# Score products of the second attention on 32 rows instead of 128, and a new order of steps

### What is the reference?

```
x = x + L0_xattn(layernorm(x), ctx, ...)     # 16 heads of 16, relative positions 16 to either side
x = x + L0_ffn(layernorm(x), ...)            # 4 experts, 256 -> 1024 -> 256, router takes one a token
# the second attention, where the change acts:
q = (query @ Wq.T).reshape(B, q_len, H, dk).transpose(0, 2, 1, 3)    # H = 16, dk = 16
k = (key @ Wk.T).reshape(B, k_len, H, dk).transpose(0, 2, 1, 3)
scores = jnp.einsum('bhqd,bhkd->bhqk', q, k) / jnp.sqrt(jnp.float32(dk))
scores = jnp.where(causal, NEG_INF, scores)
attn = jax.nn.softmax(scores, axis=-1)
out = jnp.einsum('bhqk,bhkd->bhqd', attn, v)  ... @ Wout.T + b_out
x = x + L1_ffn(layernorm(x), weight)         # rounded activations times ternary weights
```

### Which lines change?

The keys of the second attention stay in their compact form, 128 partitions by two halves. A score product takes the 32 partitions that hold its head and the neighbour's, of the queries and of the keys, so its contraction runs over 32 rows; both products of a pair use the same 32 rows, and the next pair the next 32. The four transfers that spread the keys, the zeroing of their target and the waits on them are gone. The table of the order is new: `values1`, `weigh 0` and several `probs_T` come later, the first attention's scores sooner, `b1` and the first `up` steps later, and scores 16 to 20 ahead of `down 2`. The first attention's products stay as they were.

```diff
--- before.py
+++ after.py
@@ -111,40 +111,43 @@
     scores 2
     scores 3
     scores 4, probs_T 0
-    scores 5, probs_T 1, values1 0, sums 0
+    scores 5, sums 0, probs_T 1
     scores 6
     scores 7, probs_T 2, probs_T 3
     scores 8
     scores 9, inverse 0
-    scores 10, probs_T 4, probs_T 5
+    scores 10
     scores 11
-    scores 12
-    scores 13, weigh 0, unload 0, probs_T 6, probs_T 7
-    scores 14, weigh 1, band_T 0, sums 1, unload 1, sums 2, inverse 1
-    scores 15, b1 0, probs_T 8, probs_T 9, sums 3, rel_v 0, probs_T 10, probs_T 11, out0 0
-    weigh 2, ffn_stats 0, inverse 2, probs_T 12, unload 2, ffn_in 0, probs_T 13, router 0, probs_T 14
-    probs_T 15, experts 0, weigh 3, inverse 3, up 0, up 1, unload 3, band_T 1, gelu 0
-    up 2, rel_v 1, up 3, out0 1, up 4, ffn_stats 1, up 5, ffn_in 1, up 6
-    router 1, up 7, experts 1, down 0, down 1, up 8, up 9, ffn_out 0, l1_stats 0
-    gelu 1, up 10, gelu 2, up 11, l1_in 0, up 12, l1_q 0, up 13
+    scores 12, probs_T 4
+    scores 13, probs_T 5
+    scores 14
+    scores 15, weigh 0, sums 1, probs_T 6, probs_T 7, values1 0, unload 0, inverse 1, probs_T 8
+    weigh 1, band_T 0, probs_T 9, unload 1, sums 2, probs_T 10, rel_v 0, sums 3, probs_T 11
+    inverse 2, out0 0, probs_T 12, ffn_stats 0, probs_T 13, weigh 2, ffn_in 0, unload 2, probs_T 14
+    probs_T 15, router 0, inverse 3, weigh 3, band_T 1, unload 3, experts 0, rel_v 1, up 0
+    up 1, out0 1, up 2, ffn_stats 1, up 3, up 4, up 5, ffn_in 1, up 6
+    router 1, up 7, experts 1, ffn_out 0, down 0, down 1, up 8, up 9, l1_stats 0
+    up 10, up 11, gelu 0, gelu 1, gelu 2, l1_in 0, b1 0, up 12, l1_q 0
+    up 13
     scores 16
-    scores 17, up 14, up 15, down 2, gelu 3
-    scores 18, down 3, probs_T 16, ffn_out 1, probs_T 17
-    scores 19, l1_stats 1, probs_T 18
-    scores 20
-    scores 21, probs_T 19
-    scores 22, weigh 4, l1_in 1, sums 4
-    scores 23, inverse 4, probs_T 20, l1_q 1, probs_T 21, probs_T 22, unload 4, sums 5
-    scores 24, probs_T 23
+    scores 17
+    scores 18, up 14, gelu 3, up 15
+    scores 19
+    scores 20, probs_T 16, down 2, down 3, probs_T 17, sums 4, ffn_out 1
+    scores 21, probs_T 18, l1_stats 1, probs_T 19
+    scores 22
+    scores 23, inverse 4, probs_T 20, weigh 4, probs_T 21, l1_in 1, sums 5, unload 4, probs_T 22
+    l1_q 1, probs_T 23, inverse 5
+    scores 24
     scores 25
-    scores 26
-    scores 27, inverse 5
-    scores 28, probs_T 24, weigh 5, probs_T 25, unload 5, sums 6
+    scores 26, weigh 5
+    scores 27, unload 5
+    scores 28, probs_T 24, sums 6, probs_T 25
     scores 29
-    scores 30
-    scores 31, probs_T 26, probs_T 27, out1 0, inverse 6, probs_T 28, x3_stats 0, probs_T 29, weigh 6
-    sums 7, unload 6, probs_T 30, quantise 0, probs_T 31, inverse 7, unload 7, weigh 7, out1 1
-    x3_stats 1, bit 0, quantise 1, bit 1, finish 0, finish 1
+    scores 30, out1 0, probs_T 26, probs_T 27
+    scores 31, inverse 6, x3_stats 0, sums 7, unload 6, quantise 0, probs_T 28, weigh 6, probs_T 29
+    probs_T 30, probs_T 31, inverse 7, unload 7, weigh 7, out1 1, bit 0, x3_stats 1, quantise 1
+    finish 0, bit 1, finish 1
 """
 ORDER = [(step, int(n)) for step, n in (entry.split() for entry in ORDER_TABLE.replace("\n", ",").split(",") if entry.strip())]
 
@@ -240,7 +243,7 @@
         oh_T = w0_flat[:, 4096 + C * P:4096 + (C + 1) * P].bitcast(BF16).rearrange("p (t s) -> p t s", t=T)
 
         k0 = sb("k0", [P, RG, G, S])
-        k1 = sb("k1", [P, RG, C, S])
+        k1 = sb("k1", [P, C, S])
         v0 = sb("v0", [P, T, H, ROWS])
         v1 = sb("v1", [P, T, H, ROWS])
         q_plain, XT = chunks(start_mem[:, 0:C * S]), chunks(start_mem[:, C * S:])
@@ -266,7 +269,6 @@
         X, XN, X1, FN, Y, X2, N2 = [tokens(n) for n in ("X", "XN", "X1", "FN", "Y", "X2", "N2")]
         XB, XG, FB, XB2, X3 = X, X1, FN, X2, Y
         o_ext = [o_ext0[:, :, :], XN[:, :, :].rearrange("p t (g q) -> p (t g) q", q=P)]
-        k1_plain = N2
         bd, mx_clip, mx_cut = Y[:, 0, :], Y[:, 1, :], X2[:, 0, 0:ROWS]
         wk0_plain = FN
         pack_at["k"] = wk0_plain[:, :, :].rearrange("p c d -> p (c d)")
@@ -334,7 +336,7 @@
         band_loaded = [sem(f"band_loaded{t}") for t in range(T)]
 
         k0_zeroed, k1_zeroed, w0_zeroed, v1_zeroed = [sem(f"k0_zeroed{half}") for half in range(2)], sem("k1_zeroed"), sem("w0_zeroed"), sem("v1_zeroed")
-        k1_spread, wk0_zeroed, wk0_padded, steps_spread = sem("k1_spread"), sem("wk0_zeroed"), sem("wk0_padded"), sem("steps_spread")
+        wk0_zeroed, wk0_padded, steps_spread = sem("wk0_zeroed"), sem("wk0_padded"), sem("steps_spread")
         var_ready, rs_ready = sem("var_ready"), sem("rs_ready")
         ones_made = sem("ones_made")
         zeros_made, pool_consts, steps_ready, tables_cut, pool_order, dve_order = sem("zeros_made"), sem("pool_consts"), sem("steps_ready"), sem("tables_cut"), sem("pool_order"), sem("dve_order")
@@ -411,12 +413,6 @@
                         sp.dma_start(window(w_scr[t], g), probs0[t][queries, :, keys, :].rearrange("p o k h -> p o (k h)")).then_inc(w_written[t], 16)
                     sp.wait_ge(w_written[t], 16 * RG)
                     sp.dma_start(band[:, t, :, :, :].rearrange("p o j h -> p o (j h)"), skewed(w_scr[t])).then_inc(band_loaded[t], 16)
-                elif step == "keys1":
-                    sp.wait_ge(k1_ready, 1)
-                    sp.wait_ge(k1_zeroed, 1)
-                    for r in range(RG):
-                        own = slice(ROWS * r, ROWS * (r + 1))
-                        sp.dma_start(k1[own, r, :, :], k1_plain[own, :, :]).then_inc(k1_spread, 16)
                 elif step == "b1":
                     sp.wait_ge(b1_zeroed, 1)
                     for i in range(PARTS):
@@ -452,7 +448,6 @@
             Gp.tensor_copy(step_mem[:, :].rearrange("p (m i) -> p m i", i=R), step_blocks.unsqueeze(2).broadcast_to([P, BLOCKS + 1, R])).then_inc(steps_spread, 1)
             Gp.memset(rel0[:, :, :, :], 0.0).then_inc(zeros_made, 1)
             Gp.memset(rel1[:, :, :, :], 0.0).then_inc(zeros_made, 1)
-            Gp.memset(k1[:, :, :, :], 0.0).then_inc(k1_zeroed, 1)
 
             def load_expert(e, half):
                 at = slice(half * I // 2, (half + 1) * I // 2)
@@ -596,7 +591,7 @@
                     copy(*copy_of(n)).then_inc(wt_sbuf[1], 1)
                 elif step == "keys1":
                     act.wait_ge(k1_psum, 1)
-                    copy(k1_plain[:, :, :], chunks(bank(K1_BANK))).then_inc(k1_ready, 1)
+                    copy(k1[:, :, :], chunks(bank(K1_BANK))).then_inc(k1_ready, 1)
                 elif step == "values1":
                     act.wait_ge(v1_psum, 1)
                     for t in range(T):
@@ -811,9 +806,6 @@
                     dve.wait_ge(x2_ready, n + 1)
                     norm_stats(X2[:, n, :], 6 + n)
                 elif step == "l1_in":
-                    if n == 0:
-
-                        dve.wait_ge(k1_spread, 16 * RG)
                     normed(N2[:, n, :], X2[:, n, :], 6 + n).then_inc(n2_ready, 1)
                 elif step == "l1_q":
 
@@ -930,7 +922,6 @@
                         pe.wait_ge(q0_ready, 2)
                         pe.wait_ge(k0_ready[1], 2 * RG)
                     elif n == T * PAIRS:
-                        pe.wait_ge(k1_spread, 16 * RG)
                         pe.wait_ge(x_expert_ready, C * T)
                         pe.wait_ge(ohT_sbuf, T)
                     if n % PAIRS == 0 and a >= T:
@@ -941,7 +932,8 @@
                         if a < T:
                             q, k = q0[:, h // RG, of_tile(u)], k0[:, h % RG, h // RG, :]
                         else:
-                            q, k = q1[:, u, h % 2, h // H8, :], k1[:, h % H8 // 2, h // H8, 0:nk]
+                            own = slice(ROWS * (h % H8 // 2), ROWS * (h % H8 // 2 + 1))
+                            q, k = q1[own, u, h % 2, h // H8, :], k1[own, h // H8, 0:nk]
                         ins = TE.matmul(bank(n % S_RING)[:, i * S:i * S + nk], q, k, start=True, stop=True)
                     ins.then_inc(scores_psum, 1)
                 elif step == "values0":
```

### What does the profiler show before the change?

The page is one execution under the profiler, slowest core; times in us unless marked ns, Lnnn a source line. Parts: engine busy times, 40 slices in busy tenths (PEclk is TensorE's granted clock), DMA queues, the critical chain, the costliest instruction groups (busy, mean ns, idle before and its releaser), DMA issues.

```text
span 137.1 us, 2887 instructions; the slowest of 8 cores (133.8 to 137.1 us)
## 1 busy us (share of the span) xinstructions
PE 124.8 (91%) x1016; PEld 110.5 (81%) x1016; DVE 81.2 (59%) x322; ACT 63.5 (46%) x184; POOL 45.8 (33%) x66
## 2 busy tenths in 40 slices
PE   7969999999996997995999999999999979998961
PEld 7957888889784985795999999999998848885640
DVE  5832846999998856821015144403802798879683
ACT  3033259799997452100510110023385496798210
POOL 8408999998031901043003201310000212000630
PEclk9999999999999999999999999999999999999998
DMA  4895394699935389612870000000000000000002
GB/s 117 165 326 189 117 267 116 127 164 316 375 133 122 37 267 394 259 30 89 262 276 5 0 5 0 0 0 5 0 0 0 0 0 5 0 5 0 5 0 77
DMA packets 7370, 14.57 MB, mean 106 GB/s; under 512 B 1628, under 2 KB 3932, under 8 KB 7356
## 3 DMA queue, kind: packets, MB, share of 16 engines
q1 hardware_dynamic: 4828, 6.52, 16.8%
q0 software_dynamic: 1840, 6.95, 16.8%
q10 hardware_dynamic: 688, 0.92, 1.9%
HBM read 11.24 MB, written 2.87 MB: 103 GB/s over the span
## 4 chain that ended last, share of the span: by engine, by line
PE 46%; DMA 20%; ACT 12%; DVE 10%; issue 8%; SPq 2%; POOL 0%; ACTq 0%; DVEq 0%
PE PS L867 30%; DMA w_scr<-rel 6%; ACT w L589 6%; DMA band<-w_scr 6%; PE PS L1060 5%; DMA w_mem<-in_pack_q 5%; ACT rel L589 4%; DMA w_scr<-w 4%; PE PS L945 3%; DVE sm L717 2%; SPq L411 2%; PE PS L895 1%; PE PS L913 1%; PE PS L1012 1%; PE PS L975 1%
## 5 line engine op out<-in xcount | busy, mean ns | idle before, releaser
L589 ACT ACTIVATE rel<-sm,mx 128x256 f32<-128x256 f32 (+1 forms) x48 | 24.5, 546 | 12.5 <-DVE mx L717 12.1
L438 POOL TENSOR_TENSOR rs<-rs,minus_half 128x1 f32<-128x1 f32 x10 | 6.0, 599 | 57.6 <-DVE rs L645 57.5
L717 DVE CUSTOM_DVE_ANT_0 sm<-PS,rel 128x256 f32<-128x256 f32 x32 | 18.0, 619 | 3.2 <-DMA rel<-e_scr 2.5
L867 PE MATMUL PS<-w,w_mem 128*128 128x128 f32 x128 | 15.8, 278 | 0.0
L867 PE MATMUL PS<-rel,w_mem 128*128 128x128 f32 x128 | 15.6, 278 | 0.0
L945 PE MATMUL PS<-k,q 128*128 128x256 f32 x64 | 15.2, 379 | 0.0
L867 PEld LDWEIGHTS PS<-rel,w_mem 128*128 128x128 f32 x128 | 14.9, 192 | 0.3
L867 PEld LDWEIGHTS PS<-w,w_mem 128*128 128x128 f32 x128 | 14.9, 192 | 0.2
L717 DVE CUSTOM_DVE_ANT_0 sm<-PS,mask_add 128x256 f32<-128x256 f32 (+1 forms) x32 | 9.8, 353 | 6.9 <-issue 6.8
L975 PE MATMUL PS<-const_mem,rel 128*128 128x128 f32 x80 | 12.0, 277 | 1.3 <-ACT rel L589 1.1
L945 PEld LDWEIGHTS PS<-k,q 128*128 128x128 f32 x64 | 11.7, 190 | 1.4
(11 more groups left out here) (167 smaller groups left out, 223.1 us busy)
## 6 DMA issues: line engine op xcount, KB each, us to landing
w_mem<-in_w POOLq DMA_DIRECT2D x8, 512.0 KB, 8.5
rel<-e_scr SPq DMA_DIRECT2D x8, 158.0 KB, 3.2
wf_mem<-in_wf POOLq DMA_DIRECT2D x1, 1024.0 KB, 7.6
e_scr<-band ACTq DMA_DIRECT2D x2, 384.0 KB, 3.3
band<-w_scr SPq DMA_DIRECT2D x2, 384.0 KB, 3.8
late_mem<-in_late POOLq DMA_DIRECT2D x1, 768.0 KB, 8.5
w_scr<-w SPq DMA_DIRECT2D x4, 158.0 KB, 3.8
w_scr<-rel SPq DMA_DIRECT2D x4, 158.0 KB, 7.3
```

The lines of the kernel that those rows point to most:

```text
L438: Gp.tensor_tensor(rs[:, n:n + 1], rs[:, n:n + 1], minus_half[:, :], ALU.pow).then_inc(rs_ready, 1)
L589: ins = A.activation(dst, sm[:, n % S_RING, i, 0:nk], ACT.Exp, bias=mx[:, a, h:h + 1], scale=-1.0, accum_out=sums[:, a, h:h + 1])
L717: ins = V.tensor_tensor_reduce(out=sm[:, n % S_RING, i, 0:nk], in0=bank(n % S_RING)[:, i * S:i * S + nk], in1=added, scale=1.0, scalar=3.0 ...
L867: ins = TE.matmul(dst, lhsT, rhs, start=i == 0, stop=i == len(pairs) - 1, **kw)
```

### How fast was the old version?

| what | value |
|---|---|
| time, median of 2 runs | 138.53 us (137.65 to 139.41) |
| the profiled execution's own time | 138.95 us |
| its span on the slowest core | 137.1 us (cores: 133.8 to 137.1) |
| TensorE matmul busy | 124.8 us, 91%, 1016 instructions |
| TensorE weight loads busy | 110.5 us, 81% |
| VectorE, ScalarE, GpSimd busy | 81.2, 63.5, 45.8 us |
| mean granted TensorE clock, slowest core | 0.996 of full speed |
| chain that ended last, by engine | TensorE 46%, DMA 20%, ScalarE 12%, VectorE 10%, issue 8% |

### What did the forecast say?

It took TensorE to bound the feed-forward stretch (64.85 to about 106 us) and a chain shared by TensorE, VectorE and ScalarE the second attention. 138.5 - 1.5 (overlap) - 1 (order) = 136.0 us, range 133.0 to 139.3.

### What happened to the run time?

Run time went up by 3.5%.

The changed kernel took 144.36 us (median of 11 runs, 142.18 to 146.89) against 139.43 us (10 runs) for the kernel before on the same chip: 1.0348 times as long, 95% interval 1.0278 to 1.0418. It is slower, where 136.0 us was forecast.

The account below looks back on a forecast made before the run.

Parts of the forecast that it names:

- A pair's last product runs beside the next pair's first: Second attention's score products: overlap across row groups and banks hides about a third, 4 us of 12.2 us of matmul.
- About 1.5 us of it arrive at the end: Of the 4 us overlap, mostly between 107 and 125 us, VectorE and ScalarE keep the rest; 1.5 us gained.
- a 32-row product costs as much as a 128-row one: Second attention's score products: expected equal cost, since a 32-row product streams as many columns; no size in us.
- The new order gains 1 us in the second attention: Five score pairs instead of three precede the last feed-forward products, moving VectorE and ScalarE work into their idle stretch: 1 us.
- the two terms: Second attention: the overlap's gain of about 1.5 us and the new order's of about 1 us.
- The round trip starts sooner, the moved blocks cancel it, about zero: First attention's DRAM round trip starts perhaps 3 us sooner, but transposes and two feed-forward blocks then follow: about zero.
- The strongest way to the other side: TensorE idles early without postponed transposes, repays about 3 us in its full stretch, no overlap: 141.5 us; slower had 0.09.

### Why was the prediction wrong?

The forecast was 136.0 us from 138.5, and the kernel became 3.5% slower (144.36 against 139.43 us on one chip).

**The main cause is TensorE's granted clock, which falls to half (1.2 of 2.4 GHz) in two stretches where it was full before: on the slowest core of the profile this is worth some 4.4 of the 8.8 us by which it is behind an undisturbed core of the kernel before.** On that slowest core it read 0.51 from 60 to 65 us and 0.50 from 115 to 120 us. The forecast had no term for it. The new order brings the first fall: `band_T 1` now stands ahead of two blocks of the feed-forward (`up 0`, `up 1`) that could run, TensorE waits 3.5 us for the first attention's probabilities to come back from DRAM, and behind the wait all eight cores fell. With the wait filled by products that nobody reads all eight stayed at 1.00. The 32-row products bring the second: with the new order alone no core fell there, with the whole change three of eight, with the 32-row products alone in the old order seven of eight; in one execution of that kernel the core that kept its clock took 135.2 us and the others 138.9 to 144.5. The Trainium skill ("TensorE: Matmul & The Clock Gate", Part 1) says that the throttled clock is the default state and activity releases it. The first fall agrees, behind an idle engine. In the second the trace goes beyond idleness: with constants on 32 rows put between the pairs, TensorE was busy 5.00 of 5.00 us by the profile and the clock fell to 0.50 all the same; with constants on 128 rows it stood at 1.00 in the same windows.

How much: of 96 core records of the changed kernel, the 18 with a mean clock of 0.99 or more have a median span of 135.95 us; the slowest core of each run has 142.55 us, at a clock of 0.95 (medians). The kernel before had 134.7 us on cores with that clock. The metric is the slowest of eight cores, so one fall on one core is enough. Two stretches of the profiles divide the loss, by the starts of score products and the end of the span, one core each. "Before" has a span of 133.8 us, "order alone" keeps the 128-row products, "wait filled" is the changed kernel with the unread products in the wait. The second stretch goes to the end and not to the last score product, since the new order puts two transposes and an output projection ahead of the last scores that stood behind them.

| from ... to | before | order alone, short wait | wait filled | changed, first fall only | changed, slowest core |
|---|---|---|---|---|---|
| first score to first score of the second attention, us | 74.4 | 76.4 | 78.8 | 79.6 | 81.2 |
| from there to the end of the span, us | 40.7 | 42.3 | 39.9 | 39.9 | 41.9 |

Where the second stretch starts, in the products' rows (first and last start behind the durations): before, the order alone, and the changed kernel's slowest core:

```profile
L945 PE MATMUL PS<-k,w x64: 275/378/382, 93.1 to 119.9; 128*128 128x256 f32 x32, 128*128 128x128 f32 x32
```

```profile
L948 PE MATMUL PS<-k,w x64: 275/378/382, 95.0 to 124.7; 128*128 128x256 f32 x32, 128*128 128x128 f32 x32
```

```profile
L937 PE MATMUL PS<-k,w x64: 270/373/626, 100.7 to 130.2; 32*128 32x256 f32 x32, 32*128 32x128 f32 x32
```

The fallen clock is worth up to 2.4 us in the first stretch (81.2 - 78.8) and 2.0 in the second (41.9 - 39.9), the wait about 2.4 (78.8 - 76.4), and the order costs about 2.0 (76.4 - 74.4) and 1.6 us (42.3 - 40.7) besides. The overlap returns 2.4 us (42.3 - 39.9), and the first score started 0.8 us later. The clock is the largest part, half of the core's 8.8 us (142.6 - 133.8), but not all of it. The kernel before had a slowest core too, 137.1 us: it started its scores 1.3 us later and waited 1.5 us for the band, at a full clock; against it the loss is 5.5 us. The first row is from single cores, good to about half a us. The second holds on all eight cores of each profile: 40.6 to 40.7 us before, 42.3 to 42.4 with the order alone, and with the whole change 39.8 to 39.9 on the five cores that kept their clock there and 41.8 to 41.9 on the three that did not. In the time of the whole kernel the clock's part is not resolved: with the wait filled, 29 of 32 core records had a mean clock of 0.99 or more, and the kernel was still 3.2% slower than before.

Point by point:

- "A pair's last product runs beside the next pair's first": right. Two pairs took 1.07 us where they took 1.73, three took 1.08, and busy time went from 12.2 to 7.9 us; about 4 us had been forecast. (The 64 counted there are records, two to each of 32 products.)
- "About 1.5 us of it arrive at the end": wrong in the old order and exceeded in the new. With the 32-row products alone, a core that kept its clock took 41.1 us from the second attention's first score to the end, against 40.7 before; in the new order they took 2.4 us off. Part of the reason is that a lone pair became slower: from its start to the next step 1.06 us instead of 0.87, against the premise that a 32-row product costs as much as a 128-row one. In the trace one weight load of 0.18 us is no longer hidden there: the pair's first load starts with the pair (100.76 us) and the next step's first load with that step (101.82), where before the pair's first load started 0.1 us ahead of it (103.74 and 103.85). The Trainium skill ("TensorE: Matmul & The Clock Gate", Part 3) says that weight loads overlap running products only in another row group. That would fit the size, but the 128-row products share all their rows and their loads ran beside them all the same (4.63 us of loads beside 5.00 of products from 100 to 105 us), so here the measurement goes against the rule and why the load is exposed stays open.
- "The new order gains 1 us in the second attention": this term had the wrong sign. The order alone made the way from the second attention's first score to the end 1.6 us longer, at a full clock. The row behind the term has ScalarE busy 3.57 of 5.00 us from 100 to 105 us, so ScalarE was not idle there. Of the 2.5 us that the two terms forecast together, 0.8 came where the clock held (39.9 against 40.7).
- "The round trip starts sooner, the moved blocks cancel it, about zero": this step failed. From the first score to the second attention's first score all eight cores took longer, 79.6 to 81.6 us where they had taken 74.3 to 76.7. The last exponential did end 3.3 us sooner (medians of the cores, 3 us had been forecast), but the probabilities were back no sooner: the way through DRAM took 15.8 us where it had taken 12.6 (differences of those medians). TensorE stood idle for lack of the two moved blocks, and its clock fell.
- The strongest way to the other side, idleness paid back in TensorE's full stretch (141.5 us), named idleness but put it early, for want of transposes, and left the clock out.

What stays open: why the order costs 2.0 us even where the wait was short, and 1.6 us behind it. TensorE then waited 2.8 us in sum at transposes, for ScalarE's copies, against 0.2 us on the slowest core before (which waited 1.1 us there for exponentials); that this is the cause was not tried. Nor was it tried why the way through DRAM became longer, or why some cores lose the clock in the second attention and others, with the same program, do not. With the wait filled the kernel took 141.69 us, with the two blocks put back ahead of `band_T 1` 141.25 us, both against 138.1 us before on that chip: neither came back to the time before. With the blocks put back, five cores that kept their clock there and waited only 0.2 us for the band still took 77.8 to 77.9 us for the first stretch, and the clock fell on the other three.

### What carries over to other kernels?

On a TensorE-bound kernel read the granted clock of every core beside the busy time before moving work: ready products behind a long transfer should stand ahead of the step that waits for it (here that took the wait from 3.5 to 0.2 us, and its gain in time, 1 to 2 us, is not resolved). Cutting products to few rows can cost the clock even when the engine never rests, so price it from a profile and look at the slowest core. Pack row groups where neighbours follow directly, since a lone pair gained nothing here and cost 0.2 us more.

### What did the runs show of the hardware that was not expected?

- The granted clock fell to 0.50 while TensorE was busy 5.00 of 5.00 us by the profile, with 32-row products among full ones (six of eight cores by 115 us); with 128-row constants in the same place all eight stayed at 1.00 until 125 us.
- Three pairs on three row groups took as long (1.08 us) as two pairs on two (1.07 us), and one pair alone 1.06 us.
- Two halves of a change that cost 6.1% and 6.3% alone cost 3.5% together: in the new order the overlap returned 2.4 us, and in the profiles three cores instead of seven lost the clock in the second attention.
